# Two long side pieces behind each head-weight piece in the 16-head attention rounds

## What was changed

Only the table and three round numbers change. The "s" pieces 1 to 7 move from rounds 17, 21, 24, 26, 29, 31 and 33 to rounds 18, 22, 25, 29, 32, 36 and 39, mostly with two long pieces (of "v" and "ex") between two of them. Nine expert pieces (0 to 8) stand in rounds 24 to 42, where there were five (0 to 4); the eight "o" pieces stand together in rounds 44 to 51, and the "nat" piece 5 in round 52. The layer norm statistics of the next input move from round 37 to 45, its normalisation on ScalarE from rounds 49 to 56 to rounds 52 to 59, and that of the projected output on VectorE from rounds 48 to 51 to rounds 53 to 56.

```diff
--- before.py
+++ after.py
@@ -59,11 +59,11 @@
 
 SIDE = {0: ("qk", 5), 1: ("qk", 6), 2: ("mv", 1), 3: ("q", 7), 4: ("mv", 2), 5: ("k", 7), 6: ("hs", 0), 7: ("hs", 1),
         8: ("ht", 0), 9: ("ht", 1), 10: ("v", 0), 11: ("nat", 0), 12: ("v", 1), 13: ("aT", 0), 14: ("v", 2), 15: ("s", 0), 16: ("cT", 0),
-        17: ("s", 1), 18: ("eb", 0), 19: ("nat", 1), 20: ("v", 3), 21: ("s", 2), 22: ("eb", 1), 23: ("v", 4), 24: ("s", 3),
-        25: ("v", 5), 26: ("s", 4), 27: ("nat", 2), 28: ("v", 6), 29: ("s", 5), 30: ("v", 7), 31: ("s", 6), 32: ("ex", 0),
-        33: ("s", 7), 34: ("ex", 1), 35: ("nat", 3), 36: ("o", 0), 37: ("o", 1), 38: ("o", 2), 39: ("o", 3), 40: ("ex", 2),
-        41: ("ex", 3), 42: ("ex", 4), 43: ("nat", 4), 44: ("o", 4), 45: ("o", 5), 46: ("o", 6), 47: ("o", 7), 48: ("ex", 5),
-        49: ("ex", 6), 50: ("ex", 7), 51: ("nat", 5), 52: ("ex", 8), 53: ("ex", 9), 54: ("ex", 10), 55: ("ex", 11),
+        17: ("eb", 0), 18: ("s", 1), 19: ("nat", 1), 20: ("v", 3), 21: ("eb", 1), 22: ("s", 2), 23: ("v", 4), 24: ("ex", 0),
+        25: ("s", 3), 26: ("v", 5), 27: ("nat", 2), 28: ("ex", 1), 29: ("s", 4), 30: ("v", 6), 31: ("ex", 2), 32: ("s", 5),
+        33: ("v", 7), 34: ("ex", 3), 35: ("nat", 3), 36: ("s", 6), 37: ("ex", 4), 38: ("ex", 5), 39: ("s", 7), 40: ("ex", 6),
+        41: ("ex", 7), 42: ("ex", 8), 43: ("nat", 4), 44: ("o", 0), 45: ("o", 1), 46: ("o", 2), 47: ("o", 3), 48: ("o", 4),
+        49: ("o", 5), 50: ("o", 6), 51: ("o", 7), 52: ("nat", 5), 53: ("ex", 9), 54: ("ex", 10), 55: ("ex", 11),
         56: ("ex", 12), 57: ("ex", 13), 58: ("ex", 14), 59: ("nat", 6), 60: ("ex", 15), 61: ("xT", 0), 62: ("xT", 1),
         63: ("r", 0), 64: ("r", 1), 66: ("nat", 7)}
 CYCLES = QUADS + LAG + 1
@@ -75,9 +75,9 @@
     return ("", 0) if what in ("xT", "r") and b == B - 1 else (what, i)
 
 
-X_STATS_AT, X_NORM_AT = 37, 49
+X_STATS_AT, X_NORM_AT = 45, 52
 GATE_AT, GATE_EXP_AT, TOP_AT, HEAD_EXP_AT, HEAD_AT = 4, 5, 6, 10, 11
-O_NORM_AT = 48
+O_NORM_AT = 53
 
 
 _W1, _H1, _H2, _W3 = (0, 1), (2, 3, 4, 5), (6, 7, 8, 9), (10,)
```

## The computation

```python
xn = _layernorm(x)
s = _L0_attn_ref(xn, ...)                   # softmax attention, one head of 128
g = _silu(_L0_ffn_ref(xn, ...))             # gated MLP, 512 hidden, ternary weights
x = x + s * g
xn = _layernorm(x)
s = _L1_attn_ref(xn, ...)                   # 8 heads of 64, see below
g = _silu(_L1_ffn_ref(xn, ...))             # 16 heads of 8, and experts
x = x + s * g

def _L1_attn_ref(...):
    # per token and head: a softmax over the 8 heads of q.k, the "head weights";
    # state = decay * state + (1 - decay) * weight * v    (a scan over the tokens)
    # out = (q * states + sigmoid(q * aug_param)) @ Wo + bo, then a layer norm

def _L1_ffn_ref(...):
    attn = softmax(einsum('bqhd,bkhd->bhqk', q, k) / sqrt(8))      # 16 heads
    attn_out = einsum('bhqk,bkhd->bqhd', attn, v)
    # gate: softmax over 8 experts, the top two kept
    expert_out = einsum('bsd,edf->bsef', x, W_experts) + b_experts
    return attn_out + einsum('bsef,bse->bsf', expert_out, combine)
```

## Baseline

| | |
|---|---|
| median of 3 runs | 1000.63 us (1000.05 to 1000.78) |
| profiled execution | 999.73 us, its span 997.9 us |
| TensorE busy | 953.5 us (96%) |
| ScalarE busy | 742.0 us (74%) |
| VectorE busy | 551.2 us (55%) |
| GpSimd busy | 195.0 us (20%) |
| exponentials of the rounds (L1086) | 491.0 us, 512 of 1042 ns |
| granted TensorE clock | 0.992 of full speed |

### Profiler output for the unedited kernel

How to read it: one execution, slowest core, us unless ns; L and a number is a source line. 1 busy time by engine, 2 the same in 40 slices (tenths; PEclk the granted TensorE clock), 3 DMA queues, 4 the chain that set the end, 5 groups by cost and what they waited for, 6 DMA issues and landing times.

```text
span 997.9 us, 20056 instructions
## 1 busy us (share of the span) xinstructions
PE 953.5 (96%) x8050; PEld 538.2 (54%) x8050; DVE 551.2 (55%) x1342; ACT 742.0 (74%) x915; POOL 195.0 (20%) x142
## 2 busy tenths in 40 slices
PE   4999999999899999999989999999999999999996
PEld 3788643343388863334358884334436887433431
DVE  6655735645456654564565574456447467356354
ACT  5543699989763379998956449999895436999886
POOL 1200202522210020340230002134122003024122
PEclk9899999999999999999999999999999999999998
DMA  6000133000000023200000012310000001320000
GB/s 252 1 1 1 21 48 67 1 3 2 1 22 1 1 36 49 51 2 2 2 22 1 0 14 40 50 34 1 2 1 22 1 1 20 48 46 2 2 2 24
DMA packets 17649, 22.31 MB, mean 22 GB/s; under 512 B 2992, under 2 KB 14352, under 8 KB 17296
## 3 DMA queue, kind: packets, MB, share of 16 engines
q1 hardware_dynamic: 17552, 20.99, 10.4%
HBM read 7.85 MB, written 2.10 MB: 10 GB/s over the span
## 4 chain that ended last, share of the span: by engine, by line
PE 75%; ACT 10%; DVE 8%; issue 6%; POOL 1%; DMA 0%; DVEq 0%; ACTq 0%; POOLq 0%
PE ps L1135 74%; ACT big L1086 6%; DVE st L280 1%; ACT xn L1058 1%; DVE wk L747 1%; ACT spl L1039 1%; DVE wk L571 1%; DVE mx L492 1%; PE ps L1155 1%; POOL st L898 1%; DVE xn L460 0%; DVE spl L468 0%; ACT qz L1034 0%; DVE flags L428 0%; DMA xnext<-in_x 0%
## 5 line engine op out<-in xcount | busy, mean ns | idle before, releaser
L1086 ACT ACTIVATE big<-ps 128x1024 f32<-128x1024 f32 x512 | 491.0, 1042 | 35.9 <-PE ps L1135 35.4
L1135 PE MATMUL ps<-big,vaug 128*32 128x512 f32 x2048 | 272.6, 604 | 3.8 <-DVE wk L747 2.3
L1135 PE MATMUL ps<-hid 32*128 32x512 f32 x1024 | 130.6, 492 | 5.8 <-ACT big L1086 4.0
L1135 PE MATMUL ps<-hid,fw_sb 128*128 128x512 f32 x416 | 101.2, 397 | 0.3 <-DVE hid L476 0.3
L1002 ACT ACTIVATE wk<-ps,cols_sb 128x512 f32<-128x512 f32 x64 | 40.5, 687 | 80.2 <-PE ps L1135 74.4
L898 POOL TENSOR_TENSOR st<-st 128x4 f32<-128x4 f32 x16 | 16.2, 1010 | 388.1 <-DVE st L560 288.0
L1135 PEld LDWEIGHTS ps<-hid 32*128 32x128 f32 x1024 | 49.3, 181 | 78.8 <-issue 43.0
L912 POOL TENSOR_TENSOR qz<-qz,wk 128x512 f32<-128x512 f32 x32 | 41.2, 1287 | 237.8 <-DVE wk L717 237.8
L1135 PEld LDWEIGHTS ps<-hid,fw_sb 128*128 128x128 f32 x416 | 77.5, 188 | 18.5 <-DVE hid L476 1.1
L1135 PEld LDWEIGHTS ps<-big,vaug 128*32 128x32 f32 x2048 | 41.1, 108 | 70.1 <-issue 36.5
L735 DVE SCALAR_TENSOR_TENSOR big<-ps,sm,big 128x128 f32<-128x128 f32 x128 | 44.2, 345 | 46.7 <-PE ps L1135 36.0
(11 more groups left out here) (221 smaller groups left out, 1577.2 us busy)
## 6 DMA issues: line engine op xcount, KB each, us to landing
hid<-spl SPq DMA_DIRECT2D x288, 32.0 KB
xnext<-in_x SPq DMA_DIRECT2D x4, 512.0 KB, 4.0
big<-in_fw SPq DMA_DIRECT2D x1, 1877.0 KB, 8.8
out<-qz SPq DMA_DIRECT2D x7, 256.0 KB, 2.3
hid<-one_row SPq DMA_DIRECT2D x16, 96.0 KB
wk<-in_lw SPq DMA_DIRECT2D x1, 1476.0 KB, 13.7
big<-in_fw SPq DMA_DIRECT2D x1, 939.0 KB, 10.7
cst_sb<-in_cst SPq DMA_DIRECT2D x1, 440.0 KB, 4.4
```

The lines of the kernel that those rows point to most:

```text
L1086: up(ms_exp, a.activation(prob[:, at:at + 2 * CH].rearrange("p (h n) -> p h n", n=CH), ps[:, bank:bank + 2, :], ACT.Exp, scale=HDM ** -0.5))
L1135: return t_.matmul(out_, lhsT, rhs, start=start, stop=stop, **kw)
```

## Forecast, written ahead of the run

TensorE was taken to bound runs of long rounds and ScalarE pairs of long and head-weight rounds. 1.9 us an input (7.5 us for four), less 0.2 us an input for VectorE, left 6.7 us: 994.0 us, range 991.0 to 998.5.

## Measured

The kernel needs nearly the same time, 0.28% less.

The kernel takes 997.71 us (median of 18 runs, 997.24 to 1000.31) against 1000.7 us before (median of 18 runs): the ratio is 0.9972, 95% interval 0.9965 to 0.9979. It is faster, by about 3.0 us, less than half of the 6.7 us that was forecast. The profiled execution took 997.37 us, its span is 995.6 us.

What follows compares the result with a forecast made beforehand.

Steps and rivals of the forecast that it cites:

- who sets the pace: Side-piece rounds: a long plus a head-weight round costs TensorE 3.94 us, ScalarE 4.23 us; TensorE sets runs of long rounds.
- the size of the spacing's gain: Head-weight pieces spread among long rounds: tanhs hide in ScalarE's idle time, gaining 1.9 us an input, 7.5 us for four.
- the count of rounds hidden behind a tanh: Long rounds of an input: before, four hidden wholly and four by 0.3 us; after, six wholly and seven by 0.3 us.
- ScalarE's idle time: Runs of long rounds: ScalarE idles some 0.4 to 0.5 us in each, where a tanh can hide; 0.49 us wanted by each.
- what VectorE does behind the output projection: Rounds 51 and 52: statistics on VectorE delay the copy of the head-output piece, costing 0.2 us an input.
- The way to the other side: Expert beside head-weight pieces: TensorE waits 0.4 us for the side bank at seven places, giving 1005 us; chance of slower 0.06.

## Review

### Why the gain came, and why it was less than half of the forecast

**The main cause of the gain is not the spacing of the head-weight pieces ("s") but a wait that the later normalisation removed.** Before, VectorE's normalisation of the projected output stood in round 48: it waited 0.15 us for an operation of GpSimd and took 0.94 us itself. The 0.67 us copy of the value accumulator had to follow it, and TensorE waited 0.39 us for the copy in round 50, which took 2.78 us in place of 2.33 us. With only the start of this normalisation moved from round 48 to round 53 the kernel measured a ratio of 0.9986 (0.9977 to 0.9995), and its rounds up to round 53 became 0.44 to 0.49 us shorter for each input, of the 0.67 us that the whole change gives. With everything but the spacing (the head-weight, bias and value pieces left in their old rounds) the ratio was 0.9983 (0.9974 to 0.9992), 0.40 us an input. The spacing gives the rest, 0.27 us an input.

**Right: who sets the pace.** The prediction said that TensorE sets the pace in runs of long rounds and ScalarE the pairs of a long and a head-weight round, and that a tanh can hide in a long round. After the change long rounds without a tanh near them still take TensorE's 2.31 to 2.33 us, and a head-weight round with two long ones takes 1.62 + 2.44 + 2.33 = 6.39 us, 0.11 us above TensorE's own 1.62 + 2 x 2.33 = 6.28 us. Before, where only one long piece stood between two head-weight pieces, the long round and the head-weight round behind it took 4.27, 4.36 and 4.18 us (rounds 25 and 26, 30 and 31, 32 and 33), 0.23 to 0.41 us above their own 3.95 us. So a second long piece in between saves 0.1 to 0.3 us each time.

**Wrong: the size of the spacing's gain, 1.9 us for each input; measured 0.27 us.** The step that failed is the count of rounds hidden behind a tanh. Three things stand in its place:

- It left out that the two expert-bias pieces ("eb") are long. It took four long rounds right behind a head-weight piece as wholly hidden before and six after; that is the count of the value and expert pieces alone (rounds 25, 30, 32 and 34, then 23, 26, 30, 33, 37 and 40), and with the bias rounds 18 and 22 there were six before as well. A bias piece is eight recorded matmuls of 64x32 by 512 in 1.06 us, and where no tanh covers them (rounds 17 and 21 after the change) the round takes 2.42 us. Before, both stood right behind a head-weight piece. The change freed the head-output piece of round 27, whose own length is 1.73 us, from that place, but by moving a bias piece away put the one of round 19 there, and TensorE waited 0.60 us at it. With the whole change but the bias pieces put back, each input's rounds were 0.42 us shorter than with the whole change (in all, the spacing then gives 0.69 us), and the kernel measured a ratio of 0.9959 (0.9946 to 0.9973). The Trainium skill, "TensorE: Matmul & The Clock Gate", Part 3 on packing small matmuls, says that small matmuls at separate row or column groups of the array run at the same time. The trace agrees for the scores (four matmuls of some 491 ns in 0.51 us). In a bias piece too the matmuls start four at a time, within 0.02 us, but there are two such sets, 0.45 us apart, of 601 ns a matmul; the piece takes 1.06 us and not the time of one matmul.
- It counted in ScalarE's idle time, where the gain had to be read in TensorE's waits. Added up over rounds 17 to 42 of the kernel before, the lengths exceed TensorE's own (1.62 us for a head-weight, 1.73 us for a head-output, 2.33 us for a value or expert, 2.31 us for an output-projection, 2.42 us for a bias round) by only 2.3 us, and 0.9 us of this lies in the four head-weight rounds two behind another (17, 26, 31, 33, at 1.82 to 1.92 us). That 0.9 us is the most that the second long piece could save in those rounds, and the 0.2 us of round 26 stands beside a wait for a copy of VectorE and not for ScalarE (next point); to save 1.9 us nearly every wait of the stretch would have had to go. After the change 2.0 to 2.1 us are left, 1.6 us with the bias pieces put back.
- VectorE's copy of the value accumulator took back a small part. In this stretch it falls in rounds 17, 25, 33 and 41. After the change the head-weight piece of round 25 brings TensorE to the next value matmuls sooner, and that of round 32 puts a 1.28 us scan ahead of the copy. Timeline after, second input, rounds 25 and 26, then 32 to 34:

```profile
422.42 0.69 DVE L747 COPY wk<-ps 128x512 f32<-128x512 f32 x1 [0.40 <-PE ps L1135]
...
423.25 1.06 PE L1135 MATMUL ps<-big,vaug 128*32 128x512 f32 x8 [0.31 <-ACT big L1086]
...
438.37 1.28 DVE L717 TENSOR_TENSOR_SCAN wk<-decay,wk 128x512 f32<-128x512 f32 x1
...
439.57 0.67 DVE L747 COPY wk<-ps 128x512 f32<-128x512 f32 x1
...
440.39 1.06 PE L1135 MATMUL ps<-big,vaug 128*32 128x512 f32 x8 [0.25 <-DVE wk L747]
```

The value matmuls start 0.14 us and 0.15 us after the end of the copy in both places (422.42 + 0.69 = 423.11; 439.57 + 0.67 = 440.24), and rounds 26 and 34 take 2.75 us and 2.64 us, each 0.3 us above rounds of the same kind and place (2.44 us and 2.33 us). In the first place the profile names ScalarE, an exponential of which ended in the same instant. But by the program these value matmuls need the exponentials of two rounds before, round 24, which had ended at 421.14 us (417.37 + 3.77), and the copy, so the copy is what is left. Before, the same copies made rounds 18, 26 and 34 longer by 0.14, 0.21 and 0.09 us; of round 26 before, TensorE's row is

```profile
422.48 1.06 PE L1135 MATMUL ps<-big,vaug 128*32 128x512 f32 x8 [0.21 <-DVE wk L747]
```

So the copies took back 0.6 less 0.4, some 0.2 us an input. That is an estimate from the lengths of the rounds; no run tried it.

**Half right: what VectorE does behind the output projection.** The prediction took off 0.2 us an input for statistics that delay the copy of the head-output piece of round 52. The delay came and costs 0.1 us: VectorE's last operation on that piece ends at 482.58 us (482.29 + 0.29), the expert piece of round 53 starts at 482.63 us, and the round takes 2.42 us in place of 2.33 us. The prediction did not see the much larger wait of the same kind in the kernel before, the 0.39 us of round 50, and so missed some 0.45 us of gain for each input. The two errors have opposite signs: 1.6 us an input too much for the spacing (1.9 against 0.27), 0.6 us too little for the rest (-0.2 against +0.40). They leave a forecast of 1.7 us against 0.67 us.

**The way to the other side did not come.** It was that expert pieces next to head-weight pieces would make TensorE wait 0.4 us for the side bank at seven places. After the change expert pieces stand right ahead of head-weight pieces in rounds 24, 28, 31 and 38; these rounds take 2.32 to 2.33 us and the head-weight rounds behind them 1.61 to 1.62 us, TensorE's own lengths. The sharing of VectorE did cost something at another bank: the scan behind round 32's head-weight piece held up the copy of the value accumulator, and round 34 took 0.3 us more than its own length.

### What to carry to other kernels

Before pieces of work are spread out to hide another engine's time, add up what the pacing engine really loses, round by round, from start to start; that sum is the ceiling of the gain, and busy or idle time of the other engine is not. Take the own length of every kind of piece from a round in which nothing covers it, the small pieces too. And look at each in-order engine for work that is not urgent ahead of a copy that frees a buffer: here one such place, moved by five rounds, was worth more than the reordering of twenty-six rounds.

### What was not expected of the hardware

With one tanh of 0.61 us between its exponentials ScalarE falls behind, and TensorE keeps little of that as a lead: the round behind the head-weight piece takes 2.44 us whether the piece in it alone would need 1.73 us or 2.33 us (rounds 19 and 23 after the change). The scores of a round wait for the first exponential of the round before it, so the first round behind a tanh has nearly a fixed length here: 2.34 to 2.57 us from round 16 to round 42 in every run, but for the 2.75 us of round 26 after the change, where the copy adds its part. A short piece in such a round leaves TensorE waiting.
